# A recommender tower on one core: one whole tile of layer 1 becomes a split tile at the layer's end, and groups of layers 1 and 2 change places

**Profile.** The page is one execution under the profiler, slowest core; times in us unless marked ns, Lnnn a source line. Parts: engine busy times, 40 slices in busy tenths (PEclk is TensorE's granted clock), DMA queues, the critical chain, the costliest instruction groups (busy, mean ns, idle before and its releaser), DMA issues.

```text
span 2400.6 us, 32500 instructions
## 1 busy us (share of the span) xinstructions
PE 2331.3 (97%) x7904; PEld 1495.3 (62%) x7904; DVE 2253.1 (94%) x2241; ACT 1305.2 (54%) x1534; POOL 2001.7 (83%) x1284
## 2 busy tenths in 40 slices
PE   2799999999999999999999999999999999999999
PEld 1466666666666666666666666666666666666656
DVE  3699999999999999999999999999999999999984
ACT  3355555555555555555555555555555555555553
POOL 5688988988898898898888889889888888988650
PEclk9899999999999999999999999999999999999999
DMA  8977877877887787787787788778778778877820
GB/s 200 203 180 214 234 180 206 229 191 198 222 214 186 212 229 180 209 233 185 201 224 203 194 215 223 183 210 232 181 203 229 200 194 217 214 186 213 235 70 10
DMA packets 404771, 476.58 MB, mean 199 GB/s; under 512 B 172241, under 2 KB 181457, under 8 KB 404369
## 3 DMA queue, kind: packets, MB, share of 16 engines
q1 hardware_dynamic: 304552, 310.24, 52.5%
q10 hardware_dynamic: 79722, 160.99, 21.9%
q0 software_dynamic: 20480, 5.15, 1.9%
HBM read 466.56 MB, written 9.71 MB: 198 GB/s over the span
## 4 chain that ended last, share of the span: by engine, by line
PE 95%; DMA 2%; POOL 1%; SPq 1%; ACT 0%; issue 0%; DVE 0%; ACTq 0%; DVEq 0%; POOLq 0%
PE z L733 93%; DMA xb<-x_rows 1%; DMA x_rows<-rows 1%; POOL rows L523 1%; DMA rows<-table,index 0%; SPq L434 0%; PE z L846 0%; PE z L848 0%; PE z L806 0%; PE z L851 0%; POOL low L554 0%; ACT high L900 0%; PE x L828 0%; PE prod_dve L828 0%; PE prod_dve L826 0%
## 5 line engine op out<-in xcount | busy, mean ns | idle before, releaser
L554 POOL TENSOR_TENSOR low<-prod_pool,high 128x1024 fp32r<-128x1024 f32 (+1 forms) x576 | 1379.9, 2396 | 212.9 <-ACT high L900 206.4
L733 PE MATMUL z<-prod_whole,w_whole 128*128 128x512 f32 (+2 forms) x2432 | 1129.1, 593 | 38.9 <-DVE prod_whole L609 38.9
L733 PE MATMUL z<-high,w_high 128*128 128x512 f32 (+1 forms) x1792 | 865.5, 483 | 26.8 <-ACT high L900 22.6
L900 ACT ACTIVATE high<-prod_pool 128x1024 fp32r<-128x1024 f32 (+1 forms) x576 | 611.0, 1061 | 406.9 <-DVE prod_pool L609 234.9
L733 PEld LDWEIGHTS z<-prod_whole,w_whole 128*128 128x128 f32 (+2 forms) x2432 | 460.8, 190 | 423.1 <-issue 361.4
L733 PE MATMUL z<-high,w_low 128*128 128x512 f32 (+1 forms) x1792 | 709.3, 396 | 0.0
L523 POOL DMA_INDIRECT rows<-table,index x640 | 610.5, 954 | 115.8 <-issue 98.2
L609 DVE TENSOR_TENSOR prod_pool<-xh,x 128x1024 f32<-128x1024 f32 x512 | 622.4, 1216 | 35.5 <-ACT x L878 32.8
L609 DVE TENSOR_TENSOR prod_whole<-xh,x 128x1024 f32<-128x1024 f32 (+1 forms) x576 | 615.4, 1096 | 6.1
L900 ACT ACTIVATE high<-prod_dve 128x1024 fp32r<-128x1024 f32 (+2 forms) x384 | 338.8, 882 | 482.2 <-DVE prod_dve L609 319.7
L733 PE MATMUL z<-low,w_high 128*128 128x512 f32 (+1 forms) x1664 | 553.6, 426 | 0.0
(11 more groups left out here) (52 smaller groups left out, 383.8 us busy)
## 6 DMA issues: line engine op xcount, KB each, us to landing
xh<-x_rows SPq DMA_DIRECT2D x63, 2560.0 KB, 17.7
xh<-x_rows ACTq DMA_DIRECT2D x63, 2432.0 KB, 19.1
xb<-x_rows SPq DMA_DIRECT2D x64, 546.0 KB
xb<-x_rows SPq DMA_DIRECT2D x62, 468.0 KB
xb<-x_rows SPq DMA_DIRECT2D x64, 312.0 KB
xa<-x_rows SPq DMA_DIRECT2D x190, 78.0 KB
xb<-x_rows SPq DMA_DIRECT2D x62, 234.0 KB
rows<-table,index POOLq DMA_INDIRECT x640
```

The source lines that it names most:

```text
L554: pool.tensor_tensor(low[0:g.rows, g.split_slot, 0:n, :], prod_pool[0:g.rows, g.slot, 0:n, :], high[0:g.rows, g.split_slot, 0:n, :].bitcas ...
L733: return pe.matmul(z[stage][:, :], weights[0:g.rows, table[stage, g.tiles[i]], :], src[0:g.rows, i, :], start=g.begins_layer and first, st ...
L900: act.activation(high[0:g.rows, g.split_slot, 0:n, :], src[0:g.rows, 0:n, :], ACT.Copy).then_inc(high_ready, 1)
```

**Starting point.**

| what | value |
|---|---|
| median of 3 runs (lowest to highest) | 2402.55 us (2402.54 to 2406.84) |
| the profiled execution: time, span | 2402.38 us, 2400.6 us |
| PE busy | 2331.3 us, 97% |
| DVE busy | 2253.1 us, 94% |
| POOL busy | 2001.7 us, 83% |
| ACT busy | 1305.2 us, 54% |
| mean DMA share in the 40 slices | 7 to 9 tenths |
| chain that ended last | PE 95%, nearly all of it the contraction, z L733 93% |

**Reference program.**

```python
e = stack([tbl_f[ids[:, f]] for f in range(39)], axis=1)       # (B, 39, 16), B = 2048
for idx, (W, b) in enumerate(params):                          # three layers of 128 outputs
    z = jnp.einsum('bhd,bkd,hks->bsd', x0, xk, W) + b[None, :, None]
    z = jax.nn.relu(z)
    if idx != n_layers - 1:
        xk = z[:, :half, :]                                    # feeds the next layer
        direct.append(z[:, half:, :])
    else:
        direct.append(z)
h = concatenate([sum of direct over d, dense_ctx], axis=1)
h = relu(h @ W_top1 + b_top1); h = relu(h @ W_top2 + b_top2); y = h @ W_top3
```

**Patch.** One tile of layer 1 (of 19 full ones) goes from whole to split with low parts by GpSimd, as a group of one tile that ends the layer. The tiles are numbered anew, and in layer 2 a whole pair, the VectorE group, the single whole tile and the half tile change places; layer 2 has as many tiles of each kind as before. Layer 1 has 6 whole tiles for 7, and GpSimd has 10 groups in a chunk for 9. The tables of buffers follow from the list: 15 split groups a chunk for 14, 10 whole groups for 11. The second hunk makes the rounding of an MLP weight at the very end wait for the new last group of layer 1 too.

```diff
 GROUPS = {
     0: [(WHOLE, 6, 1), (BY_DVE, 0, 2), (BY_POOL, 2, 2), (WHOLE, 4, 2)],
-    1: [(BY_DVE, HALF_TILE, 1), (BY_POOL, 0, 2), (WHOLE, 2, 2), (WHOLE, 4, 1), (BY_POOL, 5, 2),
-        (WHOLE, 7, 2), (BY_DVE, 9, 2), (BY_POOL, 11, 2), (BY_DVE, 13, 2), (BY_POOL, 15, 2),
-        (WHOLE, 17, 2)],
-    2: [(BY_POOL, 0, 2), (WHOLE, 2, 1), (WHOLE, 3, 2), (BY_POOL, 5, 2), (WHOLE, 7, 2),
-        (BY_DVE, HALF_TILE, 1), (BY_POOL, 9, 2), (BY_DVE, 11, 2), (BY_POOL, 13, 2), (WHOLE, 15, 2),
-        (WHOLE, 17, 2)],
+    1: [(BY_DVE, HALF_TILE, 1), (BY_POOL, 0, 2), (WHOLE, 2, 2), (BY_POOL, 4, 2), (WHOLE, 6, 2),
+        (BY_DVE, 8, 2), (BY_POOL, 10, 2), (BY_DVE, 12, 2), (BY_POOL, 14, 2), (WHOLE, 16, 2),
+        (BY_POOL, 18, 1)],
+    2: [(BY_POOL, 0, 2), (WHOLE, 2, 2), (BY_DVE, 4, 2), (BY_POOL, 6, 2), (WHOLE, 8, 1), (BY_POOL, 9, 2),
+        (WHOLE, 11, 2), (BY_DVE, HALF_TILE, 1), (BY_POOL, 13, 2), (WHOLE, 15, 2), (WHOLE, 17, 2)],
 }
@@
-        WT2_FREE = max(g.used for g in LAST_SPLITS if SPLIT_TILE[2, g.tiles[0]] < wt2_end)
+        WT2_FREE = max([PLAN[1, CHUNKS - 1][-1].used]
+                       + [g.used for g in LAST_SPLITS if SPLIT_TILE[2, g.tiles[0]] < wt2_end])
```

**Forecast.** TensorE was taken to bound the kernel: 0.86 - 0.69 = 0.17 us less a chunk, 10.5 us over 64 chunks, cut to 9.5 for VectorE as next limit. Off 2402.5 that gave 2393 us, range 2388 to 2404.

**After the run.** The kernel needs nearly the same time, 0.47% less.

| kernel | median (lowest to highest) | ratio to before, 95% interval |
|---|---|---|
| before | 2402.93 us (2402.54 to 2406.84) | |
| changed | 2393.17 us (2390.57 to 2393.44) | 0.9953 (0.9936 to 0.9971) |

The account below looks back on a forecast made before the run.

Parts of the forecast that it names:

- TensorE bounds the kernel where the change acts: Per chunk: 19 whole tiles and 82 split passes fill 35.2 of 35.28 us, with next to no idle time in TensorE.
- The size of the gain: TensorE's passes: two of 0.43 us fewer and three of 0.23 more, 0.17 us less a chunk, 10.5 us over 64 chunks.
- No wait for the low part at layer 1's end: Layer 1's end: GpSimd's single tile done near 1220 us, TensorE wants it near 1221.7, so no wait expected.
- GpSimd's last pair of layer 1 was to start about 1 us earlier: Layer 1's end: with one gather less ahead of it, GpSimd's last pair comes about 1 us earlier than 1216.79 to 1219.20.
- VectorE has little left and becomes the next limit: Steady chunks: VectorE, busy 36.3 of 37 us, becomes the next limit, so some of the 10.5 us may be lost.
- took 1 us off the gain for VectorE: Whole kernel: VectorE's limit may lose some of the 10.5 us, so only 9.5 is taken off 2402.5.
- The way to the other side: Each chunk: GpSimd's single tile 0.4 us late, TensorE waits; 26 us less 10.5 gained, 2418 us; slower by over 0.2%: chance 0.12.

**Why the prediction was right.**

The kernel was forecast at 2393 us and took 2393.17, a gain of 9.8 us. The main cause of the gain is that TensorE, which bounds the kernel, has less to do: a whole tile costs it two passes of 0.43 us and a split one three of 0.23, 0.17 us less for one tile a chunk. A chunk went from 35.28 to 35.11 us. With the new order kept and the tile made whole again, a chunk took 35.25 us and the kernel 2399.87 us; so the split tile gives 0.14 of the 0.17 us a chunk (0.15 without the last interval, which is not a full chunk) and 6.7 us of the gain by the medians. That the forecast came within 0.2 us of the time is luck: two misses cancel in it.

Point by point:

- "TensorE bounds the kernel where the change acts": held. Its records filled all of the 1800 us from 400 to 2200 before and after.
- The size of the gain, all of it put down to the passes: in the steady stretch it nearly held (0.14 of 0.17 us a chunk). In the medians this term was over-sized, 9.5 us forecast and 6.7 measured, and the order of the groups, which the prediction gave nothing, brought 3.4 us (the new order with the tile whole again: 2399.87 us beside 2403.23 of before). The two misses cancel in the sum. The forecast counted the passes over all 64 chunks and gave the ends of the kernel no term: between the profile of the changed kernel and that of its order with the tile whole again, the 56 full chunks gave 8.6 us, and a start later by 2.1 us and a last chunk longer by 0.4 us took 2.5 of them back; why the start is later stays open. Two figures of the forecast's working are off by little: 64 times 0.17 us is 10.9 and not 10.5, and the 35.28 us a chunk hold a last interval of 30.0 us, so that a full chunk took 35.37 before where the passes add up to 35.2. Of the order's share 0.03 us a chunk, 1.4 us over 57 chunks, shows in the steady stretch; the rest lies in the start-up, where the first ReLU of the stretch came anywhere from 328.0 to 330.6 us in kernels that differ only in the order and that tile. Whether the order makes a start-up faster stays open.
- No wait for the low part at layer 1's end: held, but by a margin that was mis-sized. The forecast had the tile's low part 1.7 us ahead of need; it was 0.34 us ahead in one chunk and 0.31 to 0.68 over 51 of them. GpSimd's last pair of layer 1 was to start about 1 us earlier; against the ReLU at layer 1's end it moved from 5.39 us ahead (1216.79, 1222.18) to 5.63 (1212.74, 1218.37), so 0.24 us, and 0.5 us in the median of the 51 chunks. From the end of that pair (1218.20 by its own figures) to near 1220 it also allowed 1.8 us for the gather and the single tile, which took 2.43 us (1215.16 to 1217.59): the single tile takes 1.30 us, more than half of a pair's 2.41.
- "VectorE has little left and becomes the next limit": that a limit stands close behind held, that it is VectorE's was not tested. With the two passes of one whole tile left out of TensorE's work and nothing else changed, 0.86 us a chunk, the kernel fell by 15.6 us and not by 55, and a chunk stopped at 34.86 us. There VectorE waited 0.23 us a chunk and GpSimd 0.52, so GpSimd may bound it as well. The forecast also took 1 us off the gain for VectorE. No such loss is seen: TensorE's records left no gap in the changed kernel, and what the passes lost lay at the start and in the last chunk. VectorE's new idle time is small: 22.9 us between 300 and 2200 us, waiting for a whole product's buffer.
- The way to the other side, GpSimd's part 0.4 us late for 2418 us: not taken here, though near. With the tile split where it had stood, TensorE waited up to 0.7 us for GpSimd at the end of nearly every layer 1, and the kernel took 2442.38 us. VectorE waited there too, up to 1.2 us for a buffer, but GpSimd ran through the layer without a wait for another engine, so it is GpSimd's own run of low parts that came too late. So the layout of layer 1 is what lets the passes be saved. That of layer 2 isn't: put back alone, it left a chunk at 35.11 us and the kernel at 2390.70 us.

GpSimd's added 88 us did not slow VectorE. The mean of VectorE's products for GpSimd, 128x1024, was 1216 ns before and 1215 ns after:

```profile
L609 DVE TENSOR_TENSOR prod_pool<-xh,x 128x1024 f32<-128x1024 f32 x512 | 622.0, 1215 | 7.5 <-ACT x L878 7.4
```

The factor x lies in PSUM and only xh in SBUF. The Trainium skill ("SBUF — State Buffer", section "SBUF: two separate sides") has the two engines share a port pair as an exclusive lock, which a VectorE instruction takes when it reads two SBUF tensors or runs in a 2-port mode. With one SBUF operand there is nothing to contend for by that rule, and the trace agrees with it: with GpSimd at work for 1670.5 of 1800 us, none of VectorE's 486 products for GpSimd between 300 and 2200 us took over 1223 ns:

```profile
L609 DVE TENSOR_TENSOR prod_pool<-xh,x x486: 679/1214/1223, 305.4 to 2198.6; 128x1024 f32<-128x1024 f32 x162
```

**What to carry to other kernels.**

Where TensorE's own work fills the time, count its passes and price each by the distance between two starts; a tile in a cheaper form is then worth nearly that difference a chunk (0.14 to 0.15 of 0.17 us here), until the next engine is reached, and less where the kernel starts and ends. Handing the extra work to an engine with idle time is right only if it fits that engine's sequence: look for the buffer that its group takes, for what else stands ahead of it, and for how long before need it ends. One tile split by the same engine gained 10 us with layer 1 laid out anew and cost 39 us where it had stood, and between 400 and 2200 us that engine was busier in the first (93%) than in the second (90%).

**What the runs showed of the hardware.**

GpSimd's subtraction of 128x512 took 1293 ns and of 128x1024 2401 ns, so 185 ns of it don't go with the size (2 x 1293 - 2401):

```profile
L554 POOL TENSOR_TENSOR low<-prod_pool,high 128x512 fp32r<-128x512 f32 x64 | 82.8, 1293 | 1.1
```

The first 100 us are not steady from kernel to kernel: from 70 to 80 us the granted clock was 0.76 before, 0.67 in the changed kernel, 0.80 with layer 2's old order and 0.69 with the tile whole again, with a DMA share of 1.05 to 1.07 in all four. The first ReLU after 300 us came at 329.9, 330.6, 328.0 and 328.5 us in the same order, so this clock alone does not order the starts. Each is from one profile, and whether the one to three us between them belong to the kernels or to the executions stays open.
